# Logits as eight more columns of the first unit, and GpSimd summing and gating the later tiles

### Which function is being tuned?

```python
# _L0_xattn_ref(ctx, z = layernorm(x)): u, delta, Bm, Cm come from projections of ctx
def step(state, xs):
    d_t, B_t, C_t, u_t = xs
    state = state * exp(d_t[..., None] * A) + (d_t * u_t)[..., None] * B_t[:, None, :]
    return state, einsum('ben,bn->be', state, C_t)
y = (ys + D[None, :, None] * u) * silu(z)            # sum over states, skip term, gate

# _L0_ffn_ref(xf = layernorm(x)):
scores = sigmoid(xf @ gate_w.T)                      # the logits, 8 experts
topk_w, topk_idx = top_k(scores, 2)
topk_w = 2.5 * topk_w / (topk_w.sum(-1, keepdims=True) + 1e-20)
shared_out = silu(xf @ shared_wg.T) * (xf @ shared_wu.T) @ shared_wd.T
h = silu(einsum('td,efd->etf', xf, exp_wg)) * einsum('td,efd->etf', xf, exp_wu)
all_out = einsum('etf,edf->etd', h, exp_wd)
routed_out = (topk_w[..., None] * all_out[topk_idx, arange(T)[:, None]]).sum(1)

x = x + tanh(g_xattn) * _L0_xattn_ref(ctx, layernorm(x))
x = x + tanh(g_ffn) * _L0_ffn_ref(layernorm(x))
```

### Which lines change?

The gate weights become eight more columns of the weights of unit 0 (`wup0`). The logits then lie behind unit 0 in its `psU` bank, and the exponential and the routing work in four strips of that bank. The task `logits` is gone. For tiles 4 to 7 the task `y_sum` is gone as well: GpSimd adds the skip term to the first half of `acc` (`fold`), then the second half to the first (`fold2`), and multiplies by the gate (`gate_y`). The task lists of the four engines are written anew; the list of SyncE stays.

```diff
+FOLD_FROM = 4
 # ORDER, around tile 6, TensorE
-down:15 up:45 spread_c:27 spread_c:28 to_features:5 up:46 logits:5 turn:16 up:47 up:48 turn:17 down:16
-up:49 up:50 spread_c:29 turn:18 down:17 up:51 turn:19 down:18 down:19 up:52 up:53 y_sum:6 up:54
-to_tokens:6 spread_c:30 spread_c:31 up:55 up:56 turn:20 up:57 to_features:6 up:58 logits:6 turn:21 up:59
+up:42 turn:15 down:13 up:43 up:44 down:14 down:15 up:45 up:46 to_features:5 spread_c:27 spread_c:28
+turn:16 up:47 up:48 turn:17 spread_c:29 up:49 up:50 turn:18 down:16 down:17 up:51 up:52 turn:19 down:18
+up:53 up:54 down:19 up:55 to_tokens:6 up:56 spread_c:30 spread_c:31 turn:20 up:57 up:58 turn:21
...
 # ORDER, around tile 6, GpSimd
-prod:51 prod:52 carry:6 scan:54 scan:55 scan:56 features_lo:5 fix:56 fix:57 scan:57 fix:58 carry:7
-prod:53 prod:54 prod:55 scan:58 scan:59 fix:59 fix:60 prod:57 prod:58 prod:59 scan:60 scan:61 variance:6
+carry:6 prod:52 features_lo:5 scan:56 fix:56 prod:53 prod:54 fix:57 carry:7 scan:57 scan:58 fix:58
+fix:59 fold:6 prod:55 scan:59 fold2:6 gate_y:6 prod:57 prod:58 scan:60 scan:61 fix:60 fix:61 fix:62
...
-        wg = sb("wg", [P, KT, NE])
-        wup = sb("wup", [P, NU, KT, 2 * FF])
+        wup0 = sb("wup0", [P, KT, 2 * FF + NE])
+        wup = sb("wup", [P, NU - 1, KT, 2 * FF])
...
+        def strip(k):
+            return psU[:, 0, 2 * FF + k * NE:2 * FF + (k + 1) * NE]
+        def gated(i):
+            return (s_yg, i + 1) if i < FOLD_FROM else (s_yg2, i - FOLD_FROM + 1)
+        def sum_done(i):
+            return (s_ys, i + 1) if i < FOLD_FROM else (s_yg2, i - FOLD_FROM + 1)
+        def skip_used(i):
+            return (s_ys, i + 1) if i < FOLD_FROM else (s_fold, 2 * (i - FOLD_FROM) + 1)
 # TensorE
-                elif task == "logits":
-                    take_sum(s_w, i + 1)
...
-                        last = pe.matmul(psB[:, 0, 0:NE], hnT[:, b % 2, k, lh * P:(lh + 1) * P],
-                                         wg[:, k, :], start=(k == 0), stop=(k == KT - 1))
...
-                    if j not in SLOT or t < SPLIT[SLOT[j]][1]:
+                    if j == 0:
+                        dst = psU[:, unit % 2, 0:2 * FF + NE]
                         for k in range(KT):
-                            last = pe.matmul(dst, hnT[:, b % 2, k, lh * P:(lh + 1) * P], wup[:, j, k, :],
+                            last = pe.matmul(dst, hnT[:, b % 2, k, lh * P:(lh + 1) * P], wup0[:, k, :],
                                              start=(k == 0), stop=(k == KT - 1))
 # ScalarE
-                    act.wait_ge(s_log, i + 1)
-                    act.activation(psB[:, 0, 0:NE], psB[:, 0, 0:NE], ACT.Exp, scale=-1.0).then_inc(s_rex, 1)
+                    act.wait_ge(s_up, NU * i + 1)
+                    act.activation(strip(0), strip(0), ACT.Exp, scale=-1.0).then_inc(s_rex, 1)
 # VectorE
-                elif task == "gate_y":
+                elif task == "gate_y" and i < FOLD_FROM:
...
                     dve.wait_ge(s_rex, i + 1)
-                    link(dve.tensor_scalar(psB[:, 0, NE:2 * NE], psB[:, 0, 0:NE], 1.0, None, ALU.add))
+                    dve.wait_ge(s_tanh, NU * i + 1)
+                    link(dve.tensor_scalar(strip(1), strip(0), 1.0, None, ALU.add))
...
 # GpSimd
+                    last_tile = tiles_in(total) - 1
+                    if k == n - 1 and last_tile >= FOLD_FROM:
+                        pool.wait_ge(s_fold, 2 * (last_tile - FOLD_FROM) + 1)
                     pool.tensor_tensor(acc[:, total % 2], before, prod[:, i % PROD_RING], ALU.add).then_inc(s_add, 1)
+                elif task == "fold":
+                    total = tile(acc[:, sum_of(part_end(i) - 1)[0] % 2], part_end(i) - 1)
+                    pool.wait_ge(s_uD, i + 1)
+                    pool.wait_ge(*added(part_end(i) - 2))
+                    pool.tensor_tensor(total[:, 0], total[:, 0], uD[:, :, :], ALU.add).then_inc(s_fold, 1)
+                elif task == "fold2":
+                    total = tile(acc[:, sum_of(part_end(i) - 1)[0] % 2], part_end(i) - 1)
+                    pool.wait_ge(*added(part_end(i) - 1))
+                    pool.tensor_tensor(total[:, 0], total[:, 0], total[:, 1], ALU.add).then_inc(s_fold, 1)
+                elif task == "gate_y" and i >= FOLD_FROM:
+                    b, h = divmod(i, LH)
+                    l0, l1 = h * P, (h + 1) * P
+                    total = tile(acc[:, sum_of(part_end(i) - 1)[0] % 2], part_end(i) - 1)
+                    pool.wait_ge(s_fold, 2 * (i - FOLD_FROM + 1))
+                    pool.wait_ge(s_sz, b + 1)
+                    pool.wait_ge(s_yT, i - 1)
+                    pool.tensor_tensor(yg[:, :, l0:l1], total[:, 0], sz[:, :, l0:l1], ALU.mult).then_inc(s_yg2, 1)
```

### What did one profiled run look like?

One profiled execution on the slowest core, in us unless ns is written; L12 is line 12 of the kernel. 1 busy time (PEld: TensorE's weight loads), 2 busy tenths in 40 slices (PEclk: granted clock), 3 DMA queues, 4 the chain that ended last, 5 costly groups with the idle time before them and its releaser, 6 DMA issues.

```text
span 254.2 us, 4103 instructions
## 1 busy us (share of the span) xinstructions
PE 218.1 (86%) x1069; PEld 162.8 (64%) x1069; DVE 215.2 (85%) x494; ACT 175.9 (69%) x536; POOL 186.3 (73%) x225
## 2 busy tenths in 40 slices
PE   8960866378787877788999999999999999999995
PEld 3430654154455644456777788788887788888884
DVE  2869999999999999999999999999998698663331
ACT  3489989898889986677767998697765562262230
POOL 0347999999999999999999999988996453220000
PEclk9996599559999999999999999999999999999999
DMA  6369956000700000000160000000000000000000
GB/s 179 123 210 408 380 170 273 1 0 3 331 4 0 0 21 0 1 4 0 44 290 23 1 1 23 0 0 4 22 0 21 0 4 0 21 4 0 8 14 21
DMA packets 7223, 16.56 MB, mean 65 GB/s; under 512 B 888, under 2 KB 6304, under 8 KB 6432
## 3 DMA queue, kind: packets, MB, share of 16 engines
q1 hardware_dynamic: 6912, 16.15, 17.0%
q10 hardware_dynamic: 288, 0.16, 0.2%
HBM read 15.19 MB, written 1.11 MB: 64 GB/s over the span
## 4 chain that ended last, share of the span: by engine, by line
PE 50%; POOL 29%; issue 15%; DVE 3%; ACT 1%; POOLq 0%; DVEq 0%
PE psD L490 14%; PE psU L641 13%; POOL acc L1088 11%; POOL dbu L1048 11%; PE psM L624 4%; PE psU L652 3%; PE psU L653 3%; PE psU L654 3%; PE psC L506 3%; POOL wlo L1109 3%; PE psD L586 1%; POOL dbu L1074 1%; POOL rs L1118 1%; POOL dnc L408 1%; DVE hs L942 1%
## 5 line engine op out<-in xcount | busy, mean ns | idle before, releaser
L1048 POOL TENSOR_TENSOR dbu<-du,bb 128x512 f32<-128x512 f32 x64 | 80.3, 1274 | 6.1 <-DVE du L419 4.3
L678 ACT ACTIVATE psA<-delta,aneg 128x127 f32<-128x127 f32 x256 | 77.7, 358 | 1.5 <-DVE hs L942 1.3
L641 PE MATMUL psU<-wup,hnT 128*128 128x352 f32 x208 | 72.5, 480 | 5.8 <-DVE hcat L856 4.6
L942 DVE TENSOR_TENSOR_SCAN hs<-psA,dbu 128x512 f32<-128x512 f32 x64 | 75.9, 1208 | 0.5 <-POOL dbu L1074 0.2
L1088 POOL TENSOR_TENSOR acc<-acc,prod 128x512 f32<-128x512 f32 x42 | 53.6, 1275 | 8.2 <-DVE prod L951 6.9
L820 ACT ACTIVATE tg<-psU 128x176 f32<-128x176 f32 x80 | 24.8, 314 | 48.7 <-PE psU L641 30.4
L641 PEld LDWEIGHTS psU<-wup,hnT 128*128 128x128 f32 x208 | 38.1, 195 | 24.3 <-DVE hcat L856 7.2
L490 PE MATMUL psD<-wdn,hT 128*128 128x256 f32 x224 | 52.2, 381 | 0.0
L490 PEld LDWEIGHTS psD<-wdn,hT 128*128 128x128 f32 x224 | 41.5, 190 | 5.9
L951 DVE TENSOR_TENSOR prod<-hs,psC 128x512 f32<-128x512 f32 x64 | 41.9, 674 | 1.1 <-POOL acc L1088 1.1
L1022 DVE SCALAR_TENSOR_TENSOR ag<-tg,psU 128x176 f32<-128x176 f32 x80 | 24.6, 327 | 17.7 <-ACT tg L820 17.2
(11 more groups left out here) (117 smaller groups left out, 308.9 us busy)
## 6 DMA issues: line engine op xcount, KB each, us to landing
bb<-brows SPq DMA_DIRECT2D x3, 2048.0 KB, 6.9
wup<-in_w_up SPq DMA_DIRECT2D x2, 1760.0 KB, 11.8
wdn<-in_w_down SPq DMA_DIRECT2D x1, 1664.0 KB, 17.9
x_sb<-in_x SPq DMA_DIRECT2D x4, 256.0 KB, 4.2
bb<-brows SPq DMA_DIRECT2D x1, 1024.0 KB, 4.9
out<-outb SPq DMA_DIRECT2D x8, 128.0 KB, 1.7
bb<-brows SPq DMA_DIRECT2D x1, 512.0 KB, 6.5
ctx_sb<-in_ctxT SPq DMA_DIRECT2D x1, 384.0 KB, 3.9
```

The lines of the kernel that those rows point to most:

```text
L641: last = pe.matmul(dst, hnT[:, b % 2, k, lh * P:(lh + 1) * P], wup[:, j, k, :], start=(k == 0), stop=(k == KT - 1))
L678: last = act.activation(dst[:, j, h, 1:], delta[:, b % 2, h, l0 + 1:l1], ACT.Exp, scale=aneg[:, h * DS + s0 + j:h * DS + s0 + j + 1])
L942: dve.tensor_tensor_scan(hs[:, i % 2], psA[:, i % DA_RING], dbu[:, i % DBU_RING], 0.0, ALU.mult, ALU.add).then_inc(s_scan, 1)
L1048: pool.tensor_tensor(tile(dbu[:, m % DBU_RING], m), du[:, b % 2, :, l0:l1].unsqueeze(1).broadcast_to(shape), bb[:, b % 2, s0:s0 + ns, l0:l ...
```

### How fast was the old version?

| | |
|---|---|
| median of three runs (lowest to highest) | 256.7 us (256.51 to 261.01) |
| the profiled execution, and its span | 256.38 us, 254.2 us |
| TensorE matmuls busy | 218.1 us (86%) |
| VectorE busy | 215.2 us (85%) |
| GpSimd busy | 186.3 us (73%) |
| ScalarE busy | 175.9 us (69%) |
| chain that ended last | TensorE 50%, GpSimd 29%, issue 15%, VectorE 3%, ScalarE 1% |

### Did it help?

Run time went down by 1.4%.

The changed kernel took 252.79 us (252.27 to 253.19), the kernel before 256.61 us (255.95 to 261.01) on the same chip. The ratio is 0.9859, with a 95% interval from 0.9828 to 0.9889: 1.4% faster, 3.8 us between the medians. One of the four runs of the kernel before, 261.01 us, was in a slower state of the chip and stands outside the ratio; by the ratio the gain is 3.6 us. The forecast was 251.3 us, with a range from 247.5 to 256.5.

The account below looks back on a forecast made before the run. The prediction took GpSimd to bound the kernel up to about 134 us and TensorE from there on. It summed 256.7 - 6.9 (sums and logits) + 1.5 (new TensorE waits) = 251.3 us, 8 in 10 between 247.5 and 256.5.

Parts of the forecast that it names:

- From 134 us to the end: Stretch after about 134 us: the chain was to run through TensorE, matmuls covering 60.77 of 61.00 us, then 22.80 and 33.64.
- Four sums of 1.29 us: TensorE's y sums of tiles 4 to 7: removing them was to take 5.2 us off the chain.
- up to 8.8 us: GpSimd, tiles 4 to 7: three added operations a tile, up to 2.2 us each tile, most fitting into its idle time.
- tiles to come late for 1.5 us: Tiles 5 and 6: GpSimd's added work was to make them a little late, opening TensorE waits of 1.5 us.
- Five logit products, 1.7 us: TensorE: removing five logit products of 0.34 us each was to take 1.7 us off the chain.
- nothing charged for the routing in the bank: Unit 0's bank: routing holds it between gate and product, but other matmuls are placed there, so no cost was charged.
- The way to the other side: State steps until the last tile: GpSimd bounds them, its 8.8 us delays tiles, near 262 us; slower by over 2%: 0.07.

### Why the prediction came out near, and which terms were off

The kernel went from 256.6 to 252.8 us, 1.4% faster; 251.3 us was forecast, 2.1% faster. The main cause of the gain is that the four later state sums left TensorE: with them put back, in the new task lists, the kernel took 257.8 us, 5.0 us more.

- From 134 us to the end the time was to run through TensorE. It did in the kernel before, whose TensorE was idle 0.23 us between 134 and 195. After the change TensorE has 2.66 us of idle time there, and its share of the chain that ended last fell from 50% to 34%: up to 180 us that chain now runs mostly through GpSimd and VectorE, and yet a run with both made lighter was only 1.4 us shorter from tile 3 to tile 7. A relief of a full engine counts only until the next limit shows.
- Four sums of 1.29 us, 5.2 us, were to leave the path. Right: putting them back lengthened an equal stretch of work, from tile 3 to tile 7, from 78.64 to 83.87 us, by 5.2 us, and the whole by 5.0 us.
- GpSimd was to get up to 8.8 us, and tiles to come late for 1.5 us. The size was right (0.73 us an operation, 8.8 us), the consequence too large. With the three operations on 16 of 256 columns GpSimd worked 5.7 us less and the stretch shortened by only 0.5 us. With the sums on TensorE, GpSimd was idle 8.8 us between 134 and 195; it had the room, and the new lists put the operations where they fit.
- Five logit products, 1.7 us, were to leave the path, with nothing charged for the routing in the bank and no term for the new lists. This is the step that failed. With logits and lists changed and the sums left on TensorE, the kernel was 1.2 us slower than before, where this step said 1.7 us faster. Part of the loss lies early: that kernel starts the last unit of tile 3 on TensorE 0.6 us later than the kernel before (138.31 against 137.71 us), though four logits ahead of it are gone. The rest lies behind it, where TensorE's idle time of 2.3 us between 134 and 195 is there without the folding as well. In the changed kernel the longest wait of that stretch, 1.09 us, is for a unit's product that stands behind two state scans (2.34 us), two gates and an output addition in VectorE's list. The Trainium skill, "Perfetto Trace Analysis", section "Tensor Engine Instruction (MATMUL, LD_WEIGHTS)", says that VectorE, ScalarE and GpSimd work strictly in order; the rows agree, the product starts only when scans and gates before it are through.
- The sum by what was measured is 256.6 - 5.0 + 1.2 = 252.8 us; it comes out by the way the two terms were measured. The forecast was 256.6 - 5.2 - 1.7 + 1.5 = 251.3 us (its first term was 256.7): the two errors, 2.9 us too hopeful on logits and lists and 1.3 to 1.5 us too careful on GpSimd, partly cancel. That the forecast came so near is in part luck.
- The way to the other side that was named, GpSimd pushing the tiles back, did not come true in the new lists, but in the old ones: there the folding alone took 264.4 us, 2.2% slower than before (interval 1.0% to 3.4%), with a wait of VectorE for GpSimd of 2.08 us and TensorE idle 6.6 us between 134 and 195. The logits alone in the old lists took 268.5 us, 4.0% slower, with TensorE waiting 11.0 us for products right behind the routing, against 1.1 us before. The change is not the sum of its halves; the rewritten lists are part of it.

Not settled: how the 1.2 us divide between routing in the bank and the order of the lists. The waits give a part. For the products right behind the routing TensorE waited 0.3 us between 134 and 195, of 2.66 us of idle time, so the bank is directly behind little of it there. Ahead of 134 us, where GpSimd and VectorE set the time more than TensorE, these waits rose from 1.1 to 3.4 us; what they cost is open. In the old lists they came to 11.0 us, so the routing in the bank is dear where the lists do not make room for it. With GpSimd and VectorE both made lighter, 2.0 of the 2.66 us of idle time stayed, though both engines were still over 90% busy there. A kernel with the routing outside the bank took 271.6 us, but there the routing itself became slower, so it decides nothing.

### What carries over to other kernels?

Where engines follow fixed lists and several are nearly full, price a relief of one by its chain time, and then look up what stands ahead of the work that feeds it in the other engines' lists: here 6.4 us of matmul time brought 3.8 us. Work moved to an engine with room must also find its place in that engine's list; the same folding gained 5.0 us in lists made for it and lost 2.2% in the old ones. To test such a change, put one half back inside the new lists rather than add one half to the old ones; that worked for the sums, but not for the logits, whose routing then came too late for other work. And compare a stretch between two equal tasks, since a lower clock early on moves everything behind it.

### What did the runs show of the hardware?

Two VectorE operations on eight columns, a `tensor_scalar` and a `scalar_tensor_tensor`, took 0.17 us with an operand in PSUM. With all operands in SBUF, in the kernel that routes outside the bank, they took 0.65 and 0.61 us in the mean, up to 1.22 and 1.17 us. The rows of that kernel show what they waited for: VectorE beside GpSimd, then VectorE alone, at a time when GpSimd had done its last operation at 243.29 us.

```profile
228.80 1.22 DVE L1027 TENSOR_SCALAR strips<-strips 128x8 f32<-128x8 f32 x1
228.71 1.27 POOL L1115 TENSOR_TENSOR acc<-acc,prod 128x512 f32<-128x512 f32 x1 [0.95 <-DVE prod L974]
...
231.29 0.33 DVE L1035 SCALAR_TENSOR_TENSOR strips<-rest,strips 128x8 f32<-128x8 f32 x1
230.87 0.72 POOL L1132 TENSOR_TENSOR yg<-acc,sz 128x256 f32<-128x256 f32 x1
...
245.99 0.17 DVE L1027 TENSOR_SCALAR strips<-strips 128x8 f32<-128x8 f32 x1
247.43 0.17 DVE L1035 SCALAR_TENSOR_TENSOR strips<-rest,strips 128x8 f32<-128x8 f32 x1
```

The first ended at 230.02 us, 0.04 us behind the GpSimd operation beside it, the second at 231.62 us, 0.03 us behind. So it is each time that one of these operations took over 0.3 us in this kernel: it ended within 0.05 us of the end of a GpSimd operation that had begun before it. Without GpSimd they take the 0.17 us that they take with an operand in PSUM. It is not SBUF alone: the reciprocal between them, SBUF to SBUF, took 0.15 us, also beside GpSimd (230.17 us). The Trainium skill, "GPSIMD Engine Reference", section "Specifications", says that GpSimd's SBUF interfaces are shared with VectorE, with contention for VectorE instructions in a 2-port mode or with two SBUF inputs. The trace agrees for the operation with two SBUF inputs; which mode the `tensor_scalar` ran in, no row here shows.
